# The first norm's statistics and powers by groups, one group's router dots on GpSimd and ScalarE, and the normal rows written from SyncE's queue ahead of W2 and b2

**Trace summary.** One profiled execution on the slowest core, in us unless ns is written; L12 is line 12 of the kernel. 1 busy time (PEld: TensorE's weight loads), 2 busy tenths in 40 slices (PEclk: granted clock), 3 DMA queues, 4 the chain that ended last, 5 costly groups with the idle time before them and its releaser, 6 DMA issues.

```text
span 214.1 us, 3740 instructions
## 1 busy us (share of the span) xinstructions
PE 157.0 (73%) x1063; PEld 126.5 (59%) x1063; DVE 119.4 (56%) x613; ACT 73.2 (34%) x231; POOL 94.2 (44%) x115
## 2 busy tenths in 40 slices
PE   0008999999969898667999974204869999999910
PEld 0003449999968782234778752102329999999910
DVE  1798912534447430356898898898303646556520
ACT  2019005353425220046756662311015353433400
POOL 8050077777300002788841303777700355463750
PEclk9999999999999999999999997555899999999995
DMA  4999615959897641111129701122488999888000
GB/s 120 305 363 303 199 32 190 366 133 376 162 387 273 248 158 34 53 37 37 37 80 317 205 0 37 39 100 100 177 277 255 312 335 300 295 305 304 3 5 0
DMA packets 28133, 38.86 MB, mean 181 GB/s; under 512 B 3381, under 2 KB 21722, under 8 KB 28113
## 3 DMA queue, kind: packets, MB, share of 16 engines
q1 hardware_dynamic: 23248, 31.83, 44.1%
q0 software_dynamic: 2752, 5.74, 9.6%
q10 hardware_dynamic: 2112, 1.05, 1.6%
HBM read 12.06 MB, written 9.25 MB: 100 GB/s over the span
## 4 chain that ended last, share of the span: by engine, by line
PE 45%; DVE 18%; DMA 11%; POOL 11%; issue 6%; SPq 3%; ACT 1%; POOLq 1%
PE bank L578 16%; PE bank L589 15%; POOL yin L361 5%; DMA spare<-blocks 3%; PE bank L528 3%; DVE norm L733 2%; DMA rows<-in_L_attn_x 2%; POOL rs L347 2%; PE bank L560 2%; POOL sorted L372 2%; DMA sorted<-rows,pos 2%; PE bank L638 2%; DMA stage<-blocks 1%; DVE stats L727 1%; PE bank L629 1%
## 5 line engine op out<-in xcount | busy, mean ns | idle before, releaser
L381 POOL DMA_INDIRECT out<-ybuf,xin x23 | 22.6, 983 | 30.3 <-DVE ybuf L1078 25.7
L528 PE MATMUL bank<-ident 128*128 128x512 f32 x52 | 28.1, 688 | 5.3 <-DMA yin<-sorted,pos 3.1
L441 ACT ACTIVATE xt<-bank 128x128 f32<-128x128 f32 x46 | 13.0, 286 | 54.9 <-PE bank L560 53.3
L354 POOL DMA_INDIRECT xin<-y,source x23 | 22.2, 966 | 20.4 <-DVE source L996 13.7
L361 POOL DMA_INDIRECT yin<-sorted,pos x16 | 16.5, 1030 | 31.4 <-DMA sorted<-ybuf 27.6
L539 PE MATMUL bank<-onehot,ones 128*128 128x128 bf16 (+3 forms) x4 | 0.9, 220 | 29.6 <-DVE onehot L814 29.6
L528 PEld LDWEIGHTS bank<-ident 128*128 128x128 f32 x52 | 10.9, 222 | 19.4 <-issue 11.6
L418 ACT ACTIVATE rows<-rows,shift,rstd 128x128 f32<-128x128 f32 x32 | 12.7, 480 | 26.9 <-DVE shift L768 26.9
L372 POOL DMA_INDIRECT sorted<-rows,pos x16 | 15.7, 978 | 13.5 <-DVE pos L869 9.1
L1062 DVE TENSOR_SCALAR hid<-bank,blocks 128x128 f32<-128x128 f32 x32 | 9.0, 345 | 20.7 <-PE bank L578 20.7
L578 PE MATMUL bank<-xt,stage 128*128 128x128 f32 x144 | 19.2, 276 | 1.3 <-DMA stage<-blocks 0.9
(11 more groups left out here) (174 smaller groups left out, 319.9 us busy)
## 6 DMA issues: line engine op xcount, KB each, us to landing
stage<-blocks SPq DMA_DIRECT2D x18, 578.0 KB, 3.9
spare<-blocks SPq DMA_DIRECT2D x12, 578.0 KB, 4.3
sorted<-empty_row SPq DMA_DIRECT2D x1, 2990.0 KB, 13.2
xin<-sorted SPq DMA_DIRECT2D x23, 130.0 KB, 3.3
blocks<-in_L_ffn_W SPq DMA_DIRECT2D x4, 512.0 KB, 7.9
blocks<-in_L_ffn_W SPq DMA_DIRECT2D x8, 256.0 KB, 8.1
sorted<-ybuf SPq DMA_DIRECT2D x23, 64.0 KB, 3.0
rows<-in_L_attn_x SPq DMA_DIRECT2D x4, 256.0 KB, 3.8
```

Of the source, the lines that this page charges most:

```text
L354: G.indirect_dma_start(xin[:, t % XIN, 0:D], None, y_d, bass.IndirectOffsetOnAxis(ap=source[:, t:t + 1].bitcast(U32), axis=0)).then_inc(xi ...
L381: G.indirect_dma_start(out_d.rearrange("b s d -> (b s) d"), bass.IndirectOffsetOnAxis(ap=xin[:, t % XIN, ID:ID + 1].bitcast(U32), axis=0), ...
L441: A.activation(xt[:, t % 3], xt_ps[t % 2], ACT.Copy).then_inc(s["xt_copied"], 1)
L528: MM(bank[3][:].rearrange("p (a n) -> p a n", a=4), ident32[:], ident32[:].rearrange("p (a n) -> p a n", a=1).to_broadcast([P, 4, P]), sta ...
```

**Timings so far.**

| quantity | value |
|---|---|
| time, median of 3 | 216.47 us (215.27 to 216.51) |
| profiled execution, its own time | 216.01 us |
| its span in the trace | 214.1 us |
| TensorE busy | 157.0 us (73%) |
| VectorE busy | 119.4 us (56%) |
| ScalarE busy | 73.2 us (34%) |
| GpSimd busy | 94.2 us (44%) |
| mean granted TensorE clock | 0.941 |

**Reference program.**

```python
def ffn(x, wr, br, W1, b1, W2, b2):            # x is normalized: (8, 256, 128); 8 experts, F = 512
    keys = jnp.einsum('btd,d->bt', x, wr) + br
    expert_idx = jnp.mod(jnp.floor(keys).astype(jnp.int32), 8)
    out = jnp.zeros_like(x)
    for e in range(8):
        h = jax.nn.relu(x @ W1[e] + b1[e])
        out = jnp.where((expert_idx == e)[..., None], h @ W2[e] + b2[e], out)
    return out

x = x + 0.5 * ffn(layernorm(x), ...)
x = x + attention(layernorm(x), ...)           # 16 heads of 8, elu(q)+1, elu(k)+1, gated
x = x + 0.5 * ffn(layernorm(x), ...)
```

**Modification.** The first norm's power becomes four GpSimd instructions, one for each group of four tiles, and each group's variances follow its own statistics on VectorE. VectorE takes the router dots of group 0 between the groups' statistics and those of groups 2 and 3 behind them; those of group 1 are multiplied on GpSimd, between its first and second power, and summed by four ScalarE activations. The four writes of the normal rows move from ScalarE's queue to SyncE's, where they now stand ahead of W2 and b2 and each waits for its rows; b2 goes behind the first two parts of W2. In `route_first` the copy of the totals is gone, and what only the copies of expert blocks need (`past`, `te_sum`, `te`) moves behind the sources, into `extra_experts`, with a semaphore of its own.

```diff
@@ -42,6 +42,7 @@
 EPS = 1e-5
 GROUPS = 4
 GT = TT // GROUPS
+SHARED = 1
...
@@ -165,9 +166,12 @@
         NORM1 = [(t, PER_BATCH) for t in range(0, TT, PER_BATCH)]
-        ROOTS = [(0, 0, TT)] + [(1, t, m) for t, m in NORM1] \
+        NORM0 = [(0, t, GT) for t in range(0, TT, GT)]
+        ROOTS = NORM0 + [(1, t, m) for t, m in NORM1] \
             + [(2, 0, HT), (2, HT, TT - PER_BATCH - HT), (2, TT - PER_BATCH, PER_BATCH)]
-        FIRST1, FIRST2 = 1, 1 + len(NORM1)
+        FIRST1, FIRST2 = GROUPS, GROUPS + len(NORM1)
+
+        RSTD1, RSTD2 = 1, 1 + len(NORM1)
         norm1_of = lambda t: next(g for g, (t0, m) in enumerate(NORM1) if t0 <= t < t0 + m)
...
@@ -253,13 +259,18 @@
             for e in range(0, E, 2):
                 sp.dma_start(w1[:, e:e + 2, :], w1_d[e:e + 2].rearrange("e p f -> p e f")).then_inc(w_in[0][e // 2], 16)
             sp.dma_start(b1raw[:], b1_d.rearrange("e (c p) -> (e c) p", p=P)).then_inc(b1_in, 16)
-            sp.dma_start(b2raw[:].rearrange("p e d -> p (e d)"),
-                         b2_d.rearrange("(a e) d -> a (e d)", a=1).to_broadcast([P, E * D])).then_inc(b2_in, 16)
+
+            for g in range(GROUPS):
+                sp.wait_ge(row_ready, (g + 1) * GT // PER_BATCH)
+                sp.dma_start(y_d.rearrange("(t p) d -> p t d", p=P)[:, group(g), :], rows[:, group(g), 0:D]).then_inc(rows_out, 16)
             for e in range(E):
+                if e == 2:
+                    sp.dma_start(b2raw[:].rearrange("p e d -> p (e d)"),
+                                 b2_d.rearrange("(a e) d -> a (e d)", a=1).to_broadcast([P, E * D])).then_inc(b2_in, 16)
                 sp.dma_start(w2[:, e, :].rearrange("p (c d) -> p c d", c=FC),
                              w2_d[e].rearrange("(c p) d -> p c d", p=P)).then_inc(w_in[1][e], 16)
-            sp.wait_ge(routed, 1)
+            sp.wait_ge(te_ready, 1)
             sp.wait_ge(bias_ready, 1)
             for arrived in chain(*w_in):
                 sp.wait_ge(arrived, 16)
...
@@ -383,7 +394,18 @@
                     bass.IndirectOffsetOnAxis(ap=xin[:, t % XIN, ID:ID + 1].bitcast(U32), axis=0),
                     ybuf[:, u, :], None, bounds_check=TOKENS - 1, oob_is_err=False).then_inc(stored[1][u], 16)
+            def products(g):
+
+                pool.wait_ge(x_in[g], 16)
+                pool.wait_ge(route_in, 32)
+                G.tensor_tensor(norm[:, group(g), :], xres[:, group(g), :],
+                                wrb[:].rearrange("p (a n) -> p a n", a=1).to_broadcast([P, GT, D]), ALU.mult
+                                ).then_inc(products_ready, 1)
+
             root(0)
+            products(SHARED)
+            for g in range(1, GROUPS):
+                root(g)
             pool.wait_ge(source_ready, 1)
             pool.wait_ge(rows_out, 16 * GROUPS)
             for t in range(NT):
...
@@ -419,17 +441,13 @@
                                        scale=rstd[2 * f][:, j:j + 1])
                 ins.then_inc(row_ready, 1)
-            def rows_to_memory(g):
-
-                act.wait_ge(row_ready, (g + 1) * GT // PER_BATCH)
-                act.dma_start(y_d.rearrange("(t p) d -> p t d", p=P)[:, group(g), :], rows[:, group(g), 0:D]).then_inc(rows_out, 16)
-
+            act.wait_ge(products_ready, 1)
+            for j in range(GT * SHARED, GT * SHARED + GT):
+                ins = A.activation(yin[:, j, :], norm[:, j, :], ACT.Identity, accum_out=dots[:, j:j + 1])
+            ins.then_inc(dots_summed, 1)
             act.wait_ge(rstd_ready, 1)
             for b in range(B):
                 rows_normal(0, b)
-                if b % 2 == 0 and b > 0:
-                    rows_to_memory(b // 2 - 1)
-            rows_to_memory(GROUPS - 1)
             def ffn(f):
                 s = L[f]
...
@@ -822,11 +840,10 @@
                 dve.wait_ge(ranked, p + 1)
                 V.tensor_tensor_scan(scan[:, 0:n], ones32[:, 0:n], r_ps[:, 1, 0:n], 0.0, ALU.mult, ALU.add)
-                V.tensor_copy(tot[:, 0:n], r_ps[:, 1, 0:n])
                 k = signal(V.tensor_reduce(cnt[p][:], by_expert(r_ps[:, 1], p), AX.X, ALU.add))
                 yield
                 dve.wait_ge(dve_step, k)
-                V.tensor_tensor(pre[:, 0:n], scan[:, 0:n], tot[:, 0:n], ALU.subtract)
+                V.tensor_tensor(pre[:, 0:n], scan[:, 0:n], r_ps[:, 1, 0:n], ALU.subtract)
                 k = signal(V.tensor_scalar(cnti[:], cnt[p][:], float(P), -1.0, ALU.max, ALU.add))
                 yield
...
@@ -841,8 +858,6 @@
                 yield
                 dve.wait_ge(dve_step, k)
                 V.tensor_tensor(by_expert(slot0, p), by_expert(rank, p), first_slot[:, :, 0:m], ALU.add)
-                V.tensor_tensor(past[p][:], extra_no[:], extra_end[p][:].rearrange("p (a e) -> p a e", a=1).to_broadcast([P, NX, E]),
-                                ALU.is_ge)
                 k = signal(V.tensor_tensor(start[p][:], extra_end[p][:], extra[p][:], ALU.subtract))
                 yield
                 dve.wait_ge(dve_step, k)
...
@@ -853,26 +868,37 @@
                                                   ALU.is_ge, ALU.mult))
                 yield
                 dve.wait_ge(dve_step, k)
-
-                V.tensor_reduce(te_sum[p][:], past[p][:], AX.X, ALU.add)
                 k = signal(V.tensor_tensor(slot1[:, 0:n], slot0[:, 0:n], beyond[:, 0:n], ALU.add))
                 yield
                 dve.wait_ge(dve_step, k)
                 k = signal(V.tensor_tensor(slot3[:, 0:n], slot1[:, 0:n], onehot[:, 0:n], ALU.mult))
+                yield
+                dve.wait_ge(dve_step, k)
+                k = signal(V.tensor_reduce(posf[:, 0:m], by_expert(slot3, p).rearrange("p e t -> p t e"), AX.X, ALU.add))
+                yield
+                dve.wait_ge(dve_step, k)
+                V.tensor_copy((pos, pos1)[f][:, t0:t1], posf[:, 0:m]).then_inc(routed, 1)
+                yield
+
+            def extra_experts(p):
+
+                f = PARTS[p][0]
+                step(V.tensor_tensor(past[p][:], extra_no[:],
+                                     extra_end[p][:].rearrange("p (a e) -> p a e", a=1).to_broadcast([P, NX, E]), ALU.is_ge))
+                ins = V.tensor_reduce(te_sum[p][:], past[p][:], AX.X, ALU.add)
                 if p == 0:
-                    V.tensor_scalar(te[:, f], te_sum[p][:], float(E - 1), None, ALU.min)
-                yield
-                dve.wait_ge(dve_step, k)
-                k = signal(V.tensor_reduce(posf[:, 0:m], by_expert(slot3, p).rearrange("p e t -> p t e"), AX.X, ALU.add))
-                yield
-                dve.wait_ge(dve_step, k)
-                V.tensor_copy((pos, pos1)[f][:, t0:t1], posf[:, 0:m]).then_inc(routed, 1)
-                yield
+                    step(ins)
+                    V.tensor_scalar(te[:, f], te_sum[p][:], float(E - 1), None, ALU.min).then_inc(te_ready, 1)
+                else:
+                    signal(ins)
             def bases(q):
+                if q == 1:
+                    extra_experts(1)
+                    dve.wait_ge(dve_step, n[0])
                 V.tensor_scalar(newer_from[q][:], extra[q][:], float(P), float(P), ALU.mult, ALU.add)
                 V.scalar_tensor_tensor(te_before[q][:], past[q][:, :, E - 1], -float(E), te_sum[q][:], ALU.mult, ALU.add)
                 k = signal(V.tensor_scalar(end0[q][:], extra_end[q][:], -1.0, extra_end[q][:, E - 1:E], ALU.mult, ALU.add))
...
@@ -994,6 +1020,7 @@
                                     ALU.is_equal, ALU.mult).then_inc(row_hot_ready, 1)
                 dve.wait_ge(source_done, 1)
                 V.tensor_scalar(source[:], source_ps, -1.0, 0.0, ALU.add, ALU.max).then_inc(source_ready, 1)
+                extra_experts(0)
             def expert_biases():
...
@@ -1099,14 +1126,19 @@
             for i in range(GROUPS):
                 dve.wait_ge(x_in[i], 16)
-                ins = tile_stats(0, GT * i, GT)
+                step(tile_stats(0, GT * i, GT))
+                variance(0, GT * i, GT)
+                if i == 0:
+                    dve.wait_ge(route_in, 32)
+                    V.tensor_reduce(wrsum[:], wrb[:], AX.X, ALU.add)
+                    tile_dots(0, GT)
+            for i in range(1, GROUPS):
+                if i != SHARED:
+                    ins = tile_dots(GT * i, GT)
             step(ins)
-            variance(0, 0, TT)
-            dve.wait_ge(route_in, 32)
-            V.tensor_reduce(wrsum[:], wrb[:], AX.X, ALU.add)
-            step(tile_dots(0, TT))
+            dve.wait_ge(dots_summed, 1)
             raw_key(0)
-            inverse_root(0)
+            inverse_root(0, GROUPS)
             dve.wait_ge(rstd_ready, 1)
             dve.wait_ge(consts_done, 1)
             run(route_experts(0))
```

(30 more changed lines are left out.)

**Estimate beforehand.** Up to the sources, one chain through VectorE's norm, the ranking, TensorE's filler and the search was taken to bound the kernel; 216.5 - 2.3 + 0.4 = 214.5, with earlier x 214.3 us, 8 in 10 between 212.4 and 216.6.

**After the run.** The edit cost 0.86% of the run time.

The change made the kernel slower: 217.97 us (216.04 to 220.07) against 215.72 us (214.87 to 217.66) in the same sessions, 20 runs of each. Three of the 20 executions of the changed kernel were slow ones and are left out of the ratio, which is 1.0086, with a 95% interval of 1.0058 to 1.0115, that is about 1.9 us more. 214.3 us had been forecast. The profiled execution has a span of 215.3 us against 214.1, and a mean granted TensorE clock of 0.919 against 0.941.

The account below looks back on a forecast made before the run.

Parts of the forecast that it names:

- The head's gain: Up to the sources of the slots: they move from 26.87 to about 24.6, about 2.3 us sooner, and this goes through.
- The new norm: First norm: VectorE's key at about 11.9 instead of 14.37, GpSimd's roots near 12.0 to 12.3, about 2.3 us sooner.
- GpSimd was not last: First norm: GpSimd may be last, with 0.7 to 1.1 us per four-column power and about 1.6 for the product.
- The shorter routing: Routing: some 0.9 us less VectorE work gives almost nothing, as TensorE's filler and pace set the search's end.
- The sum: Whole kernel: 216.5 - 2.3 + 0.4 = 214.5 us, then 214.3 if x lands sooner.
- an earlier x without W2 behind it: Kernel start: x may land sooner without W2 behind it, taking the forecast from 214.5 to 214.3 us.
- The 216.5: Whole kernel: the time before the change, in us, from which the forecast starts.
- the charge of 0.3 to 0.5 us for the late loads: First gathers: W2 and b2, 2.5 MB, start at 20 and land until about 29, costing 0.3 to 0.5 us.
- TensorE needs W2 later than that: First experts: TensorE needs W2 only after the late loads have landed, at about 29.
- its rival: First gathers and block copies: late W2 and b2 delay them 4 us or more, near 218; slower by over 1%: 0.12.
- 0 to 0.3 us for the last write: Before the gathers: last row write, issued near 20, lands in 4.7 us or less, about with the sources; costs 0 to 0.3.

**Why the prediction was wrong.**

**The main cause.** The change moved the last 2.5 MB of loads (W2 and b2) from 7 to 25 us, where they had run beside VectorE's norm, to 20 to 35 us, over the gathers that feed the first experts and ahead of the copies of expert blocks. That costs more than the head gains. In numbers, against the kernel before: with only the row writes put into SyncE's queue and W2 and b2 behind them, 218.54 us, ratio 1.012; with only the new norm and routing, 216.49 us, ratio 1.001; with both, as changed, 217.97 us, ratio 1.0086; with the whole change but W2 and b2 ahead of the writes in SyncE's queue, 216.08 us, ratio 1.0011, so that it isn't the queue of the writes; and with the whole change but half of W2 ahead of the writes, 213.97 us, ratio 0.991.

**The head's gain was forecast at 2.3 us, and it was 2.2 us,** at the sources of the slots (26.87 to 24.64), but not by the terms given. The new norm was to bring 2.3 us and brought 1.66: the key came at 12.71, not at about 11.9, because VectorE began its last statistics at 9.53 instead of 8.38. It had waited 0.3 us, until 5.44, for the router's bias to land, and was then behind the arrival of x, with four dots and the aggregations and variances of three groups in the way. GpSimd was not last, as its fourth power ended at 12.05: a power of four columns took 1.03 us and the product 1.26 us (0.7 to 1.1 and 1.6 had been estimated). The shorter routing was said to bring almost nothing, as TensorE's filler would end the search; it brought the other 0.6. The search ends when VectorE's last row is ready. VectorE starts its rows at 20.70 instead of 22.94 and takes 3.66 us for them in both kernels, and the sources follow 0.3 us behind the last. That TensorE's search began right behind its filler in the trace before didn't make TensorE the one that sets its end.

**The sum had two small faults beside that.** 216.5 - 2.3 + 0.4 is 214.6 and not 214.5. Another 0.2 us was taken off for an earlier x without W2 behind it, and no row shows such a gain: in the kernel before, W2's first part was issued at 8.07, and the last of x was there by 8.38. The 216.5 was the median of three executions; over 20 the kernel before took 215.72.

**The step that failed is the charge of 0.3 to 0.5 us for the late loads.** It had three parts wrong.

First, the landing. The loads were said to land until about 29, at 300 to 360 GB/s. They landed until 34.93, with 196, 267 and 218 GB/s for all transfers in the three stretches of 5 us from 20 us on, the gathers beside them in the last two, and SyncE's last two issues took 2.19 and 3.01 us, where one with nothing in front of it takes about 0.5.

Second, the gathers. The first one took 7.3 us to land (25.1 to 32.4), where the 23 of the kernel before took 2.6 to 5.3. TensorE stood idle for 3.50 us, and its next two times eight matmuls took 1.76 and 1.91 us instead of 1.07, with a granted clock of 0.86 between 30 and 35 us and 0.80 between 35 and 40. From the sources to the first output matmuls it is 13.2 us after (24.64 to 37.88) and 8.4 before (26.87 to 35.31): 4.8 us more, not 0.4. With the late loads in the kernel before it is 12.9 us, and with the first four parts of W2 put ahead of the row writes in the changed kernel 8.8. The Trainium skill, DMA: Bandwidth & Descriptors, "Queues, rings and completion order", says that each transfer engine serves the queues that have work in turn, a packet at a time. By that rule a gather in GpSimd's queue doesn't wait for all of W2, but shares each engine with it while W2 lasts. The trace fits that, though it doesn't show the turns: the first gather landed at 32.4, ahead of W2's last part at 34.93, and took 7.3 us, where the first ones of the kernel before, without W2 beside them, took 2.6 to 3.8.

Third, SyncE. "TensorE needs W2 later than that" was true, but it was the wrong reader. SyncE waits for all of W2 before it copies the first block, since it can't know which expert is copied. Before, that wait ended with the gathers, and the first copy went out at 33.92. After, it ended with W2 and the copy went out at 35.97, and the chain of the first experts then ran through SyncE's queue. The trace of the changed kernel with four more filling matmuls ahead of the experts shows that this second path sets the pace of the first mixture: the clock stayed at 1.00, the first output matmuls came 1.4 us sooner, but TensorE then waited 2.0 us for a block instead of 0.5 and went on only 0.3 us sooner (60.52 against 60.82). Its time, 219.08 us, shows no gain, but four executions are too few to exclude one of up to 1.2 us.

Part of the 4.8 us came back. Before, TensorE waited 1.8 us for a block at 61 us; a late start uses up such waits. By the first gather of the results, the loss is 1.0 us (84.8 against 83.8), and the span ends 1.2 later. From a gain of 2.2 us at the sources to a loss of 1.0 there are 3.2 us, where 0.4 had been charged. (These are two single executions, 1.1 us apart; the ratio says 1.9 us, and the other 0.8 isn't located.) The prediction had named this as its rival: that the late loads hold back the first gathers and the block copies by 4 us or more and end near 218. The runs had 4.8 us at the first output matmuls, of which 3.2 lasted, and 217.97 us; so this rival had the mechanism, and nearly the size.

**The gain can't be had by leaving the loads where they were, either.** With W2 and b2 ahead of the row writes the kernel took 216.49 us (writes in ScalarE's queue) and 216.08 us (in SyncE's): at 1.001 of the time before, no gain shows. The last row write then lands at 25.9 to 26.1, in 6.0 and 4.8 us, with W2 on the transfer engines until 25 us at a share of 1.0. The gathers wait for that write and start at 26.8 and 26.9, where the sources alone would let them start at 25.1. The prediction worked the head out as a chain of VectorE and TensorE, and charged 0 to 0.3 us for the last write. In the changed order that held (issued at 19.98, landed 2.3 us later). In the old order it was nearly a tie: in the trace before the last write, issued at 21.64 and with 4.3 to 5.2 us to land, was there between 25.9 and 26.8, and the sources at 27.1. No row of the chain shows that, as the chain names only what came last. What stays open is whether the last 0.6 us of those two kernels is lost. In the one with the writes in ScalarE's queue the attention's matmuls ran at a granted clock of 0.57 from 98 to 102 us, and it was 29.5 us from the first gather of the results to the last sum on the attention's input rows instead of 28.1; four of its ten executions took 214.6 to 215.2 us and six 216.4 to 217.4, these at lower mean clocks, and no run separates the edit from that.

**What to carry to other kernels.**

When a load is moved behind something, ask what is on the transfer engines in the stretch it leaves and in the one it enters: here the same 2.5 MB cost 2.6 us behind the writes, held back the writes when in front of them, and with 1 MB in front and the rest behind 1.9 of the 2.2 us came out. The DMA share by stretches shows it in the traces: before, 1.0 to 1.14 between 10 and 25 us and 0.06 to 0.19 in the 10 us behind; in the changed kernel only 0.70 and 0.49 between 10 and 20, and 0.98 and 0.84 over the first gathers. Look for every reader of the moved data, also for a queue that waits for all of it only to issue something else; and where a chain names one engine last, price the nearest other wait before a gain on that engine is counted.

**What the runs showed of the hardware.**

- The same 256 KB write took 2.3 us on half idle transfer engines, 3.2 with half of W2 early, 4.7 in the kernel before, and 5.8 beside W2 with the new norm (4.2 from SyncE's queue), all medians of four. In ScalarE's queue or in SyncE's, with W2 ahead, the last one landed at 25.9 and 26.1.
- A power on GpSimd took 2.93 us for 16 columns and 1.03 for four, so that four of them took 4.1 us; a plain product of 512 columns took 1.26 us.
- ScalarE summed a row of 128 columns in 298 ns (and 187 ns for the read of the sum, mostly beside the next one), where its rows with bias and scale from a tile took 481 ns.
- TensorE's granted clock fell to 0.86 and 0.80, with matmuls at 1.76 us per eight instead of 1.07, behind 3.5 us idle, and it stayed at 1.00 where nine fills covered them. Behind two waits of 0.8 and 0.9 us it fell to 0.76 in one kernel and stayed at 1.00 in another with the same program on TensorE.
- At 98 to 102 us the clock was 0.57 in one kernel, 0.77 in a second and 1.00 in five others with the same code there, and a pair of matmuls took 0.85 us at the lower clock and 0.43 elsewhere. In one execution x came 1.0 us later with nothing changed ahead of it. So a profile of one execution can hold a microsecond that belongs to no edit.
